# Four cross-attention layers on eight cores: scores of layers 1 to 3 as x times (query weights times keys)

## The chip, the cores and the metric

The kernel runs on all 8 cores of one Trainium2 chip, with one program and different data on each. A core takes 2 of the 16 batches (`CB` = 2) and nothing passes between cores. The metric is the device time in microseconds of the slowest core. The engines of a core are called as in the profile: PE (TensorE, matrix products), PEld (its weight loads), ACT (ScalarE), DVE (VectorE), POOL (GpSimd) and SP (the queue that issues most transfers).

## What is computed

Four layers of cross attention, each with a residual, on `x` of 16 x 256 tokens x 256 channels and a context of 77 keys x 512 channels per batch. Layer 0 has 16 heads of 16 channels, four of them sharing one key head, and a root-mean-square norm ahead of its queries. Layers 1 to 3 are alike, with 16 heads of 64 channels:

```
q = x @ Wq; k = ctx @ Wk; v = ctx @ Wv          # per head: q 256x64, k and v 77x64
logits = q @ k.T / 8 + col_bias                 # col_bias: -20 on some tokens' columns, by two masks
out = softmax(logits) @ v
x = x + out @ Wo + bo
```

All of it is float32. The order in which `x @ Wq @ k.T` is multiplied is what the change is about.

## The kernel before

Channels stand on partitions: `x[:, c, token]` has 128 channels in each of two tiles `c`. A layer's work for one core is 8 steps `k`, numbered by `where(k)`: batch `b`, half of the heads `m` (8 heads, four pairs of two heads) and half of the tokens `q` (128 tokens). One step is `score` (logits of 128 tokens x 8 heads x 77 keys in two banks of PSUM, called `scores`), `shift` on DVE (row maximum, L804, and subtraction, L809), `exponents` on ACT (L715), `totals` on DVE (sum L816, reciprocal L818), `normalise` on POOL (L942, L945), `turn` (transposes on PE, L548), and after each second step `rest` (L555) and `attend` (L596, probabilities times `u`, where `u` is values times output weights).

The matrix products of a layer that prepare the steps are jobs: `k` and `v` (four each, two head pairs at a time, L450: 8 products of 154 key columns, float32), `q` (eight, two head pairs and one batch at a time, L463: 12 products of 256 columns), `u` (L479) and `u_rest` (L493). Every job, and every `turn` and `rest`, writes to one of three PSUM banks (`work`, `WORK` = 3) in rotation. Job number n may start when job n-3 has been read out:

```
def begin(step):
    n = JOB[step]
    if n >= WORK:
        emptied(BY_JOB[n - WORK])
```

ACT reads a job first and then DVE (semaphores `hi_done` and `lo_done`). Each engine goes through the one list `ORDER`, written out by `program_order` (the table `fill`: jobs ahead of a step's `exp` and `norm`, jobs behind them) and `last_steps`, and never out of turn.

PE multiplies in two ways. A float32 product is two instructions in the trace. A product of `F32R` tiles is one, but coarser, so an operand is split into a rounded part (`hi`, by ACT) and the remainder (`lo`, by DVE or POOL), and three products are added: hi x hi, hi x lo, lo x hi. Before the change the query weights are split (`wq_hi` by ACT, L703; `wq_lo` by POOL, L957), and `x` (`x_hi` L719, `x_lo` L962), and `q_job` (L463) multiplies them so; its result goes to `q_sb` by ACT (L695) and DVE (L796). `score` then takes the two heads of a pair in the two halves of PE's 128 rows (64 channels each): two penalty products of 308 columns (L532), and eight float32 products of 77 columns with the queries as weights (L536).

The sizes of a layer's transfers: four chunks of `wkv`, `wq` and `wo`, 1 MB each, in SP's queue (L374, L385, L390).

Of the kernel before, what the change touches and what calls it, by code (L numbers as in the profile page):

```python
# [27 lines left out]
P = 128  # L28
# [38 lines left out]
def program_order():  # L67
# [15 lines left out]
    def q(l, b, *couples):  # L83
        return [(l, "q", (b, i)) for i in couples]

    def fill(l, k):

        if l == LAYERS:
            return [], []
        if l == 0:  # L90
            return [
                ([], some(0, "q0", 1) + some(0, "v0", 0)),
                ([], some(1, "k", 0)),
                ([], some(1, "k", 1)),
                ([], some(1, "k", 2) + some(1, "wq", 0)),
                ([], some(1, "k", 3) + some(1, "wq", 1)),
                ([], some(1, "v", 0)),
                ([], some(1, "v", 1)),
                (some(1, "v", 2), q(1, 0, 0, 1) + some(1, "v", 3)),
            ][k]  # L100
        if l == LAYERS - 1:
            return [
                ([], u(l - 1, 1, 1) + q(l, 0, 2, 3)),
                (some(l, "v", 1), some(l, "v", 2)),
                ([], u(l, 0, 0)),
                (some(l, "v", 3), q(l, 1, 0, 1) + some(l, "u_rest", 0)),
                ([], u(l, 0, 1)),
            ][k]
        n = l + 1
        return [  # L110
            ([], q(l, 0, 2, 3)) if l == 1 else ([], u(l - 1, 1, 1) + q(l, 0, 2, 3)),
            ([], some(l, "u_rest", 0)) if l == 1 else (some(l, "v", 1), some(l, "v", 2, 3)),
            ([], u(l, 0, 0)) if l == 1 else ([], u(l, 0, 0) + some(l, "u_rest", 0)),
            (some(n, "k", 0), some(n, "k", 1) + q(l, 1, 0, 1)) if l == 1 else (some(n, "k", 0), q(l, 1, 0, 1)),
            ([], u(l, 0, 1) + q(l, 1, 2, 3) + some(n, "wq", 0)),
            (some(n, "k", 2), some(n, "wq", 1)) if l == 1 else (some(n, "k", 1), some(n, "k", 2) + some(n, "wq", 1)),
            ([], u(l, 1, 0) + some(l, "u_rest", 1)),
            (some(n, "k", 3), q(n, 0, 0, 1) + some(n, "v", 0)),
        ][k]
# [36 lines left out]
def last_steps(l):  # L156
# [5 lines left out]
    def u(m):  # L162
# [3 lines left out]
        step("scores", 5) + step("q", (1, 2), (1, 3)) + step("turn", 3) + step("rest", 1) + step("exp", 5)  # L166
        + step("norm", 5)
# [8 lines left out]
JOBS = ("q0", "k0", "v0", "turn0", "pv0", "q", "k", "v", "u", "u_rest", "turn", "rest")  # L176
# [11 lines left out]
def build(nc, keys_in, queries_in, values_in, wkv, wq, wo, masks, tokens, out_dram):  # L188
    with ExitStack() as ctx:
# [19 lines left out]
        wq_sb = sb("wq_sb", [P, CT, PAIRS * P])  # L209
        wq_hi = sb("wq_hi", [P, CT, PAIRS * P], F32R)  # L210
        wq_lo = sb("wq_lo", [P, CT, PAIRS * P], F32R)
# [8 lines left out]
        kt = [sb(f"kt{n}", [P, PAIRS, KEYS]) for n in range(2)]  # L220
        vt = sb("vt", [P, PAIRS, KEYS])
        vr = sb("vr", [P, PAIRS, CB, SLOT])
        q_sb = sb("q_sb", [P, PAIRS, TOK])

        q_words = q_sb[:].rearrange("p j t -> p (j t)")
        k0d = q_words[:, 0:2 * CB * BFLAT].rearrange("p (m b n) -> p m b n", m=2, b=CB)
        q0_sb = q_words[:, 2 * CB * BFLAT:2 * CB * BFLAT + 2 * TOK].rearrange("p (m t) -> p m t", m=2)
        k0_sb = o0[:, 0, 0:2 * SK].rearrange("p (m n) -> p m n", m=2)
        v0_pad = sb("v0_pad", [P, CB, KVH0, PAD])
        u_hi = sb("u_hi", [P, CB, 2 * HT, C], F32R)  # L230
        u_lo = sb("u_lo", [P, CB, 2 * HT, C], F32R)
# [9 lines left out]
        with ExitStack() as first_layer:  # L241
            pT0 = [first_layer.enter_context(nc.sbuf_tensor(f"pT0_{n}", [P, 2 * HT, SQ], F32)) for n in range(2)]
        pT_hi, pT_lo = [], []
        for n in range(2):
            pT_hi.append(sb(f"pT_hi{n}", [P, HT, SQ], F32R))
            pT_lo.append(sb(f"pT_lo{n}", [P, HT, SQ], F32R))

# [16 lines left out]
        row_at = sb("row_at", [P, 3, 4])  # L264
# [37 lines left out]
        wq_hi_done = sem("wq_hi_done")  # L302
        wq_lo_done = sem("wq_lo_done")
# [43 lines left out]
        def parts(l, kind, i, pT, u, xp):  # L347
# [5 lines left out]
            if kind == "u_rest":  # L353
                return u[:, i, HP::HT, :], pair_of(bank(step))
            if kind == "turn":
# [11 lines left out]
        def _(sp):  # L367
# [31 lines left out]
        def _(pe):  # L399
# [54 lines left out]
            def q_job(l, b, i):  # L454
                out = begin((l, "q", (b, i)))

                pe.wait_ge(wq_lo_done, CT * l)
                pe.wait_ge(x_lo_done, (l - 1) * CB + b + 1)
                for t in range(2):
                    j = 2 * i + t  # L460
                    for c in range(CT):
                        for n, (wp, xp) in enumerate(((wq_hi, x_hi), (wq_hi, x_lo), (wq_lo, x_hi))):
                            last = nc.tensor.matmul(out[:, t * SQ:(t + 1) * SQ], wp[:, c, j * P:(j + 1) * P],  # L463
                                                    xp[:, c, tokens_of(b)], start=(c == 0 and n == 0),
                                                    stop=(c == CT - 1 and n == 2))
                last.then_inc(filled, 1)
# [40 lines left out]
            def score(l, k):  # L507
# [7 lines left out]
                elif k % QT == 0:  # L515

                    pe.wait_ge(lo_done, max(SECOND[l, "q", (b, 2 * m + 1)], SECOND[l, "k", 2 * m + 1]) + 1)
# [8 lines left out]
                halves = [slice(s * HD, (s + 1) * HD) for s in range(2)]  # L526
                if l == 0:
                    for s, rows in enumerate(halves):
                        last = nc.tensor.matmul(out[s], q0_sb[rows, m, ts], k0d[rows, m, b, :], start=True, stop=True)
                else:  # L530
                    for s, rows in enumerate(halves):
                        nc.tensor.matmul(out[s], penalty[rows, q * P:(q + 1) * P], key_is[rows, l - 1, :],  # L532
                                         start=True, stop=False)
                    for t in range(HP):
                        for s, rows in enumerate(halves):
# [77 lines left out]
            for l, kind, i in ORDER:  # L613
# [10 lines left out]
                elif kind == "q":  # L624
                    q_job(l, *i)
# [21 lines left out]
        def _(act):  # L647
# [31 lines left out]
            def first_keys(l, i):  # L679
                nc.scalar.mul(kt[l % 2][:, 2 * i, :], bank((l, "k", i))[:, 0:KEYS], SCALE).then_inc(hi_done, 1)  # L680

            def hi_part(l, kind, i):
                dst, src = parts(l, kind, i, pT_hi, u_hi, x_hi)
                nc.scalar.copy(dst, src).then_inc(hi_done, 1)  # L684

            def first_half(l, kind, i):
# [4 lines left out]
                elif kind == "q0":  # L691
                    ins = nc.scalar.copy(q0_sb[:, i, 0:SQ], ps[:, 0:SQ])
                else:
                    b, i = i
                    ins = nc.scalar.copy(q_sb[:, 2 * i, tokens_of(b)], ps[:, 0:SQ])  # L695
                ins.then_inc(hi_done, 1)

            def wq_hi_part(l, c):
                act.wait_ge(wq_in, 16 * l)
                if l > 1:  # L700

                    act.wait_ge(filled, JOB[l - 1, "q", (1, COUPLES - 1)] + 1)
                nc.scalar.copy(wq_hi[:, c, :], wq_sb[:, c, :]).then_inc(wq_hi_done, 1)  # L703
# [18 lines left out]
            for half in range(2):  # L722
                rows = slice(half * HD, half * HD + 4)
                act.dma_start(mrow[rows], masks).then_inc(mask_in, 16)
                act.dma_start(tok[rows].rearrange("p l k -> p (l k)"), tokens).then_inc(mask_in, 16)
# [10 lines left out]
            for l, kind, i in ORDER:  # L736
                if kind in JOBS:
# [5 lines left out]
                    elif kind in ("k0", "q0", "q"):  # L743
# [9 lines left out]
                elif kind == "wq":  # L753
                    wq_hi_part(l, i)
# [6 lines left out]
        def _(dve):  # L761
# [17 lines left out]
            def second_keys(l, i):  # L779
                nc.vector.tensor_scalar(kt[l % 2][:, 2 * i + 1, :], bank((l, "k", i))[:, KEYS:2 * KEYS], SCALE, None,  # L780
                                        ALU.mult).then_inc(lo_done, 1)

            def lo_part(l, kind, i):
                dst, src = parts(l, kind, i, pT_lo, u_lo, x_lo)
                hi, _ = parts(l, kind, i, pT_hi, u_hi, x_hi)
                nc.vector.tensor_tensor(dst, src, hi.bitcast(F32), ALU.subtract).then_inc(lo_done, 1)  # L786

            def second_half(l, kind, i):

                ps = bank((l, kind, i))[:, SQ:2 * SQ]  # L790
                if kind == "q0":
                    dst = q0_sb[:, i, SQ:2 * SQ]
                else:
                    b, i = i
                    dst = q_sb[:, 2 * i + 1, tokens_of(b)]
                nc.vector.tensor_copy(dst, ps).then_inc(lo_done, 1)  # L796
# [46 lines left out]
            def mask_parted():  # L843
# [3 lines left out]
                dve.wait_ge(mask_in, 16 * 4)  # L847
# [38 lines left out]
            for l, kind, i in ORDER:  # L886
# [5 lines left out]
                elif (l, kind, i) in SECOND:  # L892
# [5 lines left out]
                    elif kind in ("q0", "q"):  # L898
                        second_half(l, kind, i)
                        if (kind, i) == ("q0", 0):  # L900
# [23 lines left out]
        def _(pool):  # L924
# [65 lines left out]
            for kind, (first, apart) in enumerate(((0, 2), (1, 2), (0, 1))):  # L990
                at = row_at[:, kind, :].rearrange("p (a b) -> p a b", a=2)
# [94 lines left out]
```

## Time and profile before

| | us |
|---|---|
| runs of the kernel before (three), median | 252.22 (251.69 to 252.72) |
| the profiled execution, its own time | 253.28 |
| span of its slowest core, from the first to the last instruction | 251.5 |
| spans of the eight cores | 248.1 to 251.5 |
| PE busy | 233.6 (93%) |
| DVE busy | 155.9 (62%) |
| ACT busy | 96.6 (38%) |
| POOL busy | 74.8 (30%) |

The profiled execution took 1.06 us more than the median, and 1.8 us of it lie outside the span. Busy time counts every record to its modelled end; records of PE overlap, so the pace of a stream of products is read from the time between starts or from the chain of waits, and not from the mean length of a record.

### The profile page before, as it was taken

What the parts mean: (1) busy time and instruction counts of PE and PEld (TensorE: products, weight loads), DVE (VectorE), ACT (ScalarE), POOL (GpSimd) and SP (SyncE); (2) the same over time, 40 slices, a digit from 0 to 9 for tenths busy, and PEclk for the clock granted to TensorE, in tenths of its full rate; (3) what the DMA queues carried; (4) which work ended last, traced back from release to release, by engine and by line L of the source; (5) the groups of instructions that cost most, each with busy time, mean ns of one, the idle gap of its engine ahead of it and who ended that gap; (6) DMA issues with size and microseconds to landing.
All of it is one profiled execution on the core that took longest, in us unless ns stands there. A gap on an engine that the chain in (4) does not pass through costs nothing.

```text
span 251.5 us, 5207 instructions; the slowest of 8 cores (248.1 to 251.5 us)
## 1 busy us (share of the span) xinstructions
PE 233.6 (93%) x2152; PEld 202.2 (80%) x2152; DVE 155.9 (62%) x300; ACT 96.6 (38%) x212; POOL 74.8 (30%) x124
## 2 busy tenths in 40 slices
PE   1999996999989999999999999999999999999795
PEld 0568773979858889879899698896998978887694
DVE  0159899463578456785566575466754758668861
ACT  2324653243445324453232432544333324325430
POOL 5223364121224223642202231354312132222220
PEclk9999998599999999999999999999999999999999
DMA  6980417032600400004037600040224000000101
GB/s 157 301 304 3 167 53 285 16 154 65 272 0 3 167 3 0 3 0 169 5 163 233 270 3 0 3 167 3 89 82 167 3 0 0 3 0 4 42 3 42
DMA packets 3655, 21.37 MB, mean 85 GB/s; under 512 B 424, under 2 KB 944, under 8 KB 1328
## 3 DMA queue, kind: packets, MB, share of 16 engines
q1 hardware_dynamic: 3600, 21.03, 24.0%
q8 instruction: 17, 0.28, 0.4%
q14 instruction: 6, 0.05, 0.1%
q10 hardware_dynamic: 32, 0.01, 0.0%
HBM read 20.51 MB, written 0.52 MB: 84 GB/s over the span
## 4 chain that ended last, share of the span: by engine, by line
PE 77%; DVE 14%; ACT 3%; DMA 2%; issue 1%; POOL 1%; DVEq 0%; ACTq 0%
PE out_ps L596 18%; PE work L450 17%; PE work L463 14%; PE scores L536 8%; PE work L479 5%; PE work L548 3%; PE scores L532 3%; DVE ex L809 3%; DVE total L816 3%; DVE top L804 2%; DMA k_words<-keys_in 2%; PE work L428 2%; DVE u_lo L786 2%; PE work L555 1%; PE work L576 1%
## 5 line engine op out<-in xcount | busy, mean ns | idle before, releaser
L942 POOL TENSOR_TENSOR probs<-ex,recip 128x512 f32<-128x512 f32 x24 | 25.4, 1060 | 111.6 <-DVE recip L818 111.6
L450 PE MATMUL work<-k_words,wkv_sb 128*128 128x154 f32 x384 | 57.2, 305 | 0.3 <-DVE kt L780 0.3
L450 PEld LDWEIGHTS work<-k_words,wkv_sb 128*128 128x128 f32 x384 | 53.1, 195 | 3.2 <-issue 1.2
L596 PE MATMUL out_ps<-pT_hi,u_hi 128*128 128x256 f32 x120 | 35.2, 294 | 0.0
L816 DVE TENSOR_REDUCE total<-ex 128x8 f32<-128x616 f32 x32 | 25.4, 794 | 14.0 <-ACT ex L715 11.7
L596 PE MATMUL out_ps<-pT_lo,u_hi 128*128 128x256 f32 x120 | 33.9, 283 | 0.0
L596 PE MATMUL out_ps<-pT_hi,u_lo 128*128 128x256 f32 x120 | 33.9, 282 | 0.0
L786 DVE TENSOR_TENSOR u_lo<-work,u_hi 128x512 fp32r<-128x512 f32 x30 | 19.3, 680 | 15.8 <-ACT u_hi L684 15.8
L463 PE MATMUL work<-x_hi,wq_hi 128*128 128x256 f32 x96 | 28.5, 297 | 0.6 <-ACT vr L676 0.6
L715 ACT ACTIVATE ex<-ex 128x616 f32<-128x616 f32 x24 | 17.2, 718 | 29.2 <-DVE ex L809 29.1
L804 DVE TENSOR_REDUCE top<-scores 128x8 f32<-128x616 f32 x32 | 25.3, 789 | 4.0 <-PE scores L536 3.4
L809 DVE TENSOR_TENSOR ex<-scores,top 128x616 f32<-128x616 f32 x32 | 25.6, 800 | 3.1
L463 PE MATMUL work<-x_hi,wq_lo 128*128 128x256 f32 x96 | 27.1, 282 | 0.0
L463 PE MATMUL work<-x_lo,wq_hi 128*128 128x256 f32 x96 | 27.1, 282 | 0.0
L536 PE MATMUL scores<-kt,q_sb 64*128 64x77 f32 x384 | 24.3, 266 | 0.0
L596 PEld LDWEIGHTS out_ps<-pT_hi,u_hi 128*128 128x128 f32 x120 | 22.9, 191 | 1.5 <-issue 0.8
L684 ACT CAST u_hi<-work 128x512 fp32r<-128x512 f32 x30 | 16.2, 587 | 20.4 <-PE work L479 19.7
L536 PEld LDWEIGHTS scores<-kt,q_sb 64*128 64x128 f32 x384 | 24.0, 187 | 0.0
L786 DVE TENSOR_TENSOR pT_lo<-work,pT_hi 128x512 fp32r<-128x512 f32 (+1 forms) x36 | 20.4, 595 | 5.9 <-ACT pT_hi L684 5.8
L596 PEld LDWEIGHTS out_ps<-pT_lo,u_hi 128*128 128x128 f32 x120 | 22.9, 191 | 0.0
L596 PEld LDWEIGHTS out_ps<-pT_hi,u_lo 128*128 128x128 f32 x120 | 22.9, 191 | 0.0
L684 ACT CAST pT_hi<-work 128x512 fp32r<-128x512 f32 (+1 forms) x36 | 17.5, 518 | 7.9 <-PE work L548 7.0
(97 smaller groups left out, 336.7 us busy)
## 6 DMA issues: line engine op xcount, KB each, us to landing
wkv_sb<-wkv SPq DMA_DIRECT2D x12, 1024.0 KB, 5.5
wq_sb<-wq SPq DMA_DIRECT2D x3, 1024.0 KB, 8.6
wo_sb<-wo SPq DMA_DIRECT2D x3, 1024.0 KB, 4.9
q_words<-queries_in SPq DMA_DIRECT2D x1, 769.0 KB, 7.5
out<-q_words SPq DMA_DIRECT2D x4, 128.0 KB, 1.8
k_words<-keys_in SPq DMA_DIRECT2D x1, 436.0 KB, 4.8
v_words<-values_in SPq DMA_DIRECT2D x1, 387.0 KB, 8.5
mrow<-masks ACTq DMA_DIRECT2D x2, 4.0 KB
```

Source lines behind the costliest of these rows:

```text
L450: last = nc.tensor.matmul(out[:, j * KEYS:(j + 1) * KEYS], wkv_sb[n % 2][:, e, at:at + P], ctx_sb[:, e, :], start=(e == 0), stop=(e == ET ...
L463: last = nc.tensor.matmul(out[:, t * SQ:(t + 1) * SQ], wp[:, c, j * P:(j + 1) * P], xp[:, c, tokens_of(b)], start=(c == 0 and n == 0), sto ...
L479: last = nc.tensor.matmul(out[swapped][at:at + MAIN, i * C:(i + 1) * C], vt[rows, j, b * SK:b * SK + MAIN], wo_sb[rows, j, :], start=True, ...
L536: last = nc.tensor.matmul(out[s][:, t * SK:(t + 1) * SK], q_sb[rows, m * HP + t, ts], kt[l % 2][rows, m * HP + t, b * SK:(b + 1) * SK], st ...
L596: last = nc.tensor.matmul(out_ps[:, c, :], up[:, b, m * HT + t, cs], pp[s % 2][:, t, :], start=(m == 0 and c == 0 and t == 0 and i == 0), ...
L684: nc.scalar.copy(dst, src).then_inc(hi_done, 1)
L715: nc.scalar.activation(e, e, ACT.Exp).then_inc(exped, 1)
L786: nc.vector.tensor_tensor(dst, src, hi.bitcast(F32), ALU.subtract).then_inc(lo_done, 1)
L804: nc.vector.tensor_reduce(t, s, AX.X, ALU.max).then_inc(maxed, 1)
L809: nc.vector.tensor_tensor(ex[n % 3][:].rearrange("p (a h n) -> p a h n", a=2, n=SK), s, t.unsqueeze(3).to_broadcast((P, 2, HH // 2, SK)), ...
L816: nc.vector.tensor_reduce(total[n % 2][:], heads(ex[n % 3][:]), AX.X, ALU.add).then_inc(totalled, 1)
L942: nc.gpsimd.tensor_tensor(main, e[:, :, :, 0:MAIN], r.unsqueeze(3).to_broadcast((P, HP, 2, MAIN)), ALU.mult)
```

## The change

In layers 1 to 3 the logits are formed as `x @ (Wq k^T)`. A new job `g` multiplies a head's query weights (64 channels of the head x 256 channels of x, stored transposed) by its keys; the result, 256 channels x 77 keys per head and batch, is split into `g_hi` and `g_lo`. `score` multiplies `x_hi` and `x_lo` by it over two channel tiles. The `q` jobs, `q_sb`, and the split of the query weights are gone.

```
 def fill(l, k):                       # layers 1 and 2, n = l + 1
-            ([], q(l, 0, 2, 3)) if l == 1 else ([], u(l - 1, 1, 1) + q(l, 0, 2, 3)),
-            ([], some(l, "u_rest", 0)) if l == 1 else (some(l, "v", 1), some(l, "v", 2, 3)),
-            ([], u(l, 0, 0)) if l == 1 else ([], u(l, 0, 0) + some(l, "u_rest", 0)),
-            (some(n, "k", 0), some(n, "k", 1) + q(l, 1, 0, 1)) if l == 1 else (some(n, "k", 0), q(l, 1, 0, 1)),
-            ([], u(l, 0, 1) + q(l, 1, 2, 3) + some(n, "wq", 0)),
...
+            ([], g(l, 2)) if l == 1 else ([], u(l - 1, 1, 1) + g(l, 2)),
+            (some(l, "v", 1), g(l, 3) + some(l, "v", 2)),
+            ([], u(l, 0, 0)),
+            (some(l, "v", 3), some(l, "u_rest", 0) + some(n, "k", 0)),
+            ([], u(l, 0, 1)),
+            (some(n, "k", 1), g(n, 0) + some(n, "k", 2)),
             ([], u(l, 1, 0) + some(l, "u_rest", 1)),
-            (some(n, "k", 3), q(n, 0, 0, 1) + some(n, "v", 0)),
+            (some(n, "k", 3), g(n, 1) + some(n, "v", 0)),
...
+            def g_jobs(l, i, c):
+                out = [begin((l, "g", (i, c, s))) for s in range(2)]
+                pe.wait_ge(lo_done, SECOND[l, "k", i] + 1)
+                if i == 0 and c == 0:
+                    pe.wait_ge(wq_in, 16 * l)
+                for t in range(2):
+                    j = 2 * i + t
+                    for s in range(2):
+                        rows = slice(s * HD, (s + 1) * HD)
+                        last = nc.tensor.matmul(out[s][:, t * KEYS:(t + 1) * KEYS], wq_sb[rows, j, c * P:(c + 1) * P],
+                                                kt[rows, j, :], start=True, stop=True)
+                        if t == 1:
+                            last.then_inc(filled, 1)
...
             def score(l, k):
-                    for s, rows in enumerate(halves):
-                        nc.tensor.matmul(out[s], penalty[rows, q * P:(q + 1) * P], key_is[rows, l - 1, :],
+                    for s in range(2):
+                        nc.tensor.matmul(out[s], penalty[:, q * P:(q + 1) * P], key_is[:, l - 1, :],
                                          start=True, stop=False)
-                    for t in range(HP):
-                        for s, rows in enumerate(halves):
-                            last = nc.tensor.matmul(out[s][:, t * SK:(t + 1) * SK], q_sb[rows, m * HP + t, ts],
-                                                    kt[l % 2][rows, m * HP + t, b * SK:(b + 1) * SK],
-                                                    start=False, stop=(t == HP - 1))
+                    for c in range(CT):
+                        for n, (xp, gp) in enumerate(((x_hi, g_hi), (x_hi, g_lo), (x_lo, g_hi))):
+                            for s in range(2):
+                                last = nc.tensor.matmul(out[s], xp[:, c, ts],
+                                                        gp[:, c, b, m, s].rearrange("p t n -> p (t n)"),
+                                                        start=False, stop=(c == CT - 1 and n == 2))
...
                 # SP's queue, per layer
-                for n in range(2):
-                    load_chunk(l, n)
+                load_chunk(l, 0)
                 if l > 1:
-                    sp.wait_ge(wq_lo_done, CT * (l - 1))
+                    sp.wait_ge(filled, JOB[l - 1, "g", (COUPLES - 1, CT - 1, 1)] + 1)
                 sp.dma_start(wq_sb[:], wq[l - 1]).then_inc(wq_in, 16)
+                load_chunk(l, 1)
```

A `g` couple (two head pairs) is four jobs, numbered one behind another: for each of the two channel tiles `c`, one bank for each head `s` of the pairs. `hi_part` and `lo_part` read each of them (128 x 308). In layer 0 the table now has `g(1, 0)` and `g(1, 1)` in steps 3 and 5 and one `v` job in place of four; in layer 3 the jobs `v(3, 2)` and `v(3, 3)` stand in step 3 and `u(3, 0, 1)` in step 5. `kt` has one buffer in place of two, and two small transfers of the masks are gone.

PE's order in step 5 of layer 1 (L450 and L448 are k jobs of layer 2, L548 and L550 a turn, L596 attend). Before:

```order
L450 MATMUL work<-k_words,wkv_sb 128x154 [waits wkv_in1,lo_done]
L450 MATMUL work<-k_words,wkv_sb 128x154 x7
L548 MATMUL work<-ident,probs 128x128 [waits normed,lo_done]
L548 MATMUL work<-ident,probs 128x128 x3
L532 MATMUL scores<-key_is,penalty 128x308 [waits shifted,lo_done]
```

The same place of the changed kernel:

```order
L448 MATMUL work<-k_words,wkv_sb 128x154 [waits lo_done]
L448 MATMUL work<-k_words,wkv_sb 128x154 x7
L462 MATMUL work<-kt,wq_sb 128x154 [waits lo_done,wq_in]
L462 MATMUL work<-kt,wq_sb 128x154 x3
L462 MATMUL work<-kt,wq_sb 128x154 [waits lo_done]
L462 MATMUL work<-kt,wq_sb 128x154 x3
L448 MATMUL work<-k_words,wkv_sb 128x154 [waits wkv_in1,lo_done]
L448 MATMUL work<-k_words,wkv_sb 128x154 x7
L550 MATMUL work<-ident,probs 128x128 [waits normed,lo_done]
L550 MATMUL work<-ident,probs 128x128 x3
L533 MATMUL scores<-key_is,penalty 128x308 [waits shifted]
```

A couple of `g` stands between two k jobs, as two groups of four products; the second group has a wait on `lo_done` of its own, which is the read-out of the first group's first bank.

DVE's order at the same place of the changed kernel (before, no `g_lo` stands there):

```order
L792 TENSOR_REDUCE top<-scores 128x8 [waits scored]
L797 TENSOR_TENSOR ex<-scores,top 128x616 [waits maxed,normed]
L773 TENSOR_SCALAR kt<-work 128x154 [waits hi_done]
L804 TENSOR_REDUCE total<-ex 128x8 [waits exped]
L806 RECIPROCAL recip<-total 128x8 [waits totalled]
L779 TENSOR_TENSOR g_lo<-work,g_hi 128x2x2x77 [waits hi_done] x4
L773 TENSOR_SCALAR kt<-work 128x154 [waits hi_done]
L779 TENSOR_TENSOR pT_lo<-work,pT_hi 128x4x128 [waits hi_done]
```

The four reads of a couple stand behind the step's sum and reciprocal.

PE's order in step 0 of layer 2 of the changed kernel, behind an attend (L478 `u`, L557 `rest`):

```order
L478 MATMUL work<-wo_sb,vt 64x256 [waits lo_done]
L478 MATMUL work<-wo_sb,vt 64x256 x7
L462 MATMUL work<-kt,wq_sb 128x154 [waits lo_done]
L462 MATMUL work<-kt,wq_sb 128x154 x3
L462 MATMUL work<-kt,wq_sb 128x154 [waits lo_done]
L462 MATMUL work<-kt,wq_sb 128x154 x3
L550 MATMUL work<-ident,probs 128x128 [waits normed,lo_done]
L550 MATMUL work<-ident,probs 128x128 x3
L557 MATMUL work<-ident,probs 128x128 [waits lo_done]
L557 MATMUL work<-ident,probs 128x128
```

Before, 24 products of two `q` jobs (L463) stood between the `u` pair and the turn; now a `u` pair (two banks), four `g` jobs, a turn and a rest follow one another, each waiting for the job three ahead of it.

## Rows read from the trace of the kernel before

**Rows 1.** The page: busy time of the engines, and the chain that ended last.

```profile
PE 233.6 (93%) x2152; PEld 202.2 (80%) x2152; DVE 155.9 (62%) x300; ACT 96.6 (38%) x212; POOL 74.8 (30%) x124
...
PE 77%; DVE 14%; ACT 3%; DMA 2%; issue 1%; POOL 1%; DVEq 0%; ACTq 0%
```

**Rows 2.** Chain of waits, 105.7 to 123 us: start, length, engine and line, records.

```profile
105.71 1.03 PE work L479 x16
...
108.14 0.66 PE work L548 x4
...
110.36 2.30 PE work L450 x16
112.65 2.88 PE work L463 x24
115.53 2.10 PE work L450 x16
...
118.07 0.34 PE scores L532 x2
118.41 0.85 PE scores L536 x16
119.26 3.79 PE out_ps L596 x30
```

**Rows 3.** Waits of PE: for whom, us in total, times, longest.

```profile
PE work L479 <- DVE pT_lo L786: 2.7, 2, 1.6
PE work L576 <- DVE vr L776: 1.9, 1, 1.9
PE work L555 <- DVE u_lo L786: 1.3, 2, 0.8
PE scores L532 <- DVE q_sb L796: 1.2, 3, 0.5
```

**Rows 4.** Groups by shape: line, engine, operation, count, busy us, mean ns of one.

```profile
L684 ACT CAST pT_hi<-work 128x256 fp32r<-128x256 f32 x12 | 4.6, 379 | 0.6 <-PE work L555 0.6
L684 ACT CAST pT_hi<-work 128x512 fp32r<-128x512 f32 x24 | 14.0, 588 | 7.3 <-PE work L548 7.0
L786 DVE TENSOR_TENSOR pT_lo<-work,pT_hi 128x256 fp32r<-128x256 f32 x12 | 5.0, 413 | 0.0
L786 DVE TENSOR_TENSOR pT_lo<-work,pT_hi 128x512 fp32r<-128x512 f32 x24 | 16.4, 686 | 5.9 <-ACT pT_hi L684 5.8
L957 POOL TENSOR_TENSOR wq_lo<-wq_sb,wq_hi 128x1024 fp32r<-128x1024 f32 x6 | 14.2, 2371 | 8.3 <-ACT wq_hi L703 8.3
```

**Rows 5.** DVE in order of time, after the scores that ended at 110.36 and at 129.01 us.

```profile
114.45 0.20 DVE L818 RECIPROCAL recip<-total 128x8 f32<-128x8 f32 x1
...
133.29 0.20 DVE L818 RECIPROCAL recip<-total 128x8 f32<-128x8 f32 x1
```

**Rows 6.** A v job's read-out in order of time: its first piece (ACT), its last (DVE).

```profile
131.34 0.29 ACT L673 COPY vt<-work 128x154 f32<-128x154 f32 x1 [2.85 <-PE work L450]
...
132.14 0.29 DVE L776 COPY vr<-work 64x26 f32<-64x26 f32 x2
```

**Rows 7.** Chain of waits in layer 0: the first and the last piece before PE's.

```profile
16.88 0.82 ACT ex L713
...
41.90 0.30 DVE vr L776 x2
```

**Rows 8.** Busy time in 38 to 48 us and 233 to 238 us: PEclk is third from the end.

```profile
core 0: us, PE busy (x) PEld busy (x) DVE busy (x) ACT busy (x) POOL busy (x), PEclk, DMA share, GB/s
...
233.00:238.00 5.00, 3.47 (x23) 2.51 (x24) 3.48 (x7) 2.35 (x5) 1.52 (x3) 0.66 0.05 16
...
core 2: us, PE busy (x) PEld busy (x) DVE busy (x) ACT busy (x) POOL busy (x), PEclk, DMA share, GB/s
38.00:48.00 10.00, 8.11 (x48) 6.03 (x47) 7.59 (x12) 3.22 (x8) 4.04 (x3) 0.71 0.43 167
```

**Rows 9.** The page: transfers of `wq`, count, KB, us to landing.

```profile
wq_sb<-wq SPq DMA_DIRECT2D x3, 1024.0 KB, 8.6
```

More of the change, by code:

```diff
@@ L81, in u, with g @@
         return [(l, "u", (b, m, swapped)) for swapped in range(2)]
-    def q(l, b, *couples):
-        return [(l, "q", (b, i)) for i in couples]
+    def g(l, i):
+        return [(l, "g", (i, c, s)) for c in range(CT) for s in range(2)]
     def fill(l, k):
-        if l == LAYERS:
-            return [], []
         if l == 0:
@@ L165, in last_steps @@
     return (
-        step("scores", 5) + step("q", (1, 2), (1, 3)) + step("turn", 3) + step("rest", 1) + step("exp", 5)
-        + step("norm", 5)
+        step("scores", 5) + [(l, "u", (0, 1, swapped)) for swapped in range(2)] + step("turn", 3) + step("rest", 1)
+        + step("exp", 5) + step("norm", 5)
         + step("scores", 6) + step("turn", 4) + step("attend", (1, 0)) + step("exp", 6) + step("norm", 6)
@@ L175 @@
 ORDER = program_order()
-JOBS = ("q0", "k0", "v0", "turn0", "pv0", "q", "k", "v", "u", "u_rest", "turn", "rest")
+JOBS = ("q0", "k0", "v0", "turn0", "pv0", "k", "v", "g", "u", "u_rest", "turn", "rest")
 JOB = {step: n for n, step in enumerate(s for s in ORDER if s[1] in JOBS)}
@@ L218, in build @@
         x_lo = sb("x_lo", [P, CT, TOK], F32R)
-        kt = [sb(f"kt{n}", [P, PAIRS, KEYS]) for n in range(2)]
+        kt = sb("kt", [P, PAIRS, KEYS])
         vt = sb("vt", [P, PAIRS, KEYS])
         vr = sb("vr", [P, PAIRS, CB, SLOT])
[L223 to L227, printed above, removed]
+        g_hi = sb("g_hi", [P, CT, CB, 2, 2, HP, SK], F32R)
+        g_lo = sb("g_lo", [P, CT, CB, 2, 2, HP, SK], F32R)
         k0_sb = o0[:, 0, 0:2 * SK].rearrange("p (m n) -> p m n", m=2)
         v0_pad = sb("v0_pad", [P, CB, KVH0, PAD])
-        u_hi = sb("u_hi", [P, CB, 2 * HT, C], F32R)
-        u_lo = sb("u_lo", [P, CB, 2 * HT, C], F32R)
         row_is = sb("row_is", [P, HH])
@@ L354, in parts @@
                 return u[:, i, HP::HT, :], pair_of(bank(step))
+            if kind == "g":
+                i, c, s = i
+                return (g[:, c, :, i // 2, s, i % 2 * 2:i % 2 * 2 + 2, :].rearrange("p b t n -> p t b n"),
+                        bank(step)[:, 0:2 * KEYS].rearrange("p (t b n) -> p t b n", t=2, b=CB))
             if kind == "turn":
@@ L721, in _ @@
             act.wait_ge(masks_zeroed, 2)
[L722 to L725, printed above, removed]
+            act.dma_start(mrow[0:4], masks).then_inc(mask_in, 16)
+            act.dma_start(tok[0:4].rearrange("p l k -> p (l k)"), tokens).then_inc(mask_in, 16)
             act.wait_ge(ones_set, 1)
@@ L779, in second_keys @@
             def second_keys(l, i):
-                nc.vector.tensor_scalar(kt[l % 2][:, 2 * i + 1, :], bank((l, "k", i))[:, KEYS:2 * KEYS], SCALE, None,
+                nc.vector.tensor_scalar(kt[:, 2 * i + 1, :], bank((l, "k", i))[:, KEYS:2 * KEYS], SCALE, None,
                                         ALU.mult).then_inc(lo_done, 1)
             def lo_part(l, kind, i):
-                dst, src = parts(l, kind, i, pT_lo, u_lo, x_lo)
-                hi, _ = parts(l, kind, i, pT_hi, u_hi, x_hi)
+                dst, src = parts(l, kind, i, pT_lo, u_lo, g_lo)
+                hi, _ = parts(l, kind, i, pT_hi, u_hi, g_hi)
                 nc.vector.tensor_tensor(dst, src, hi.bitcast(F32), ALU.subtract).then_inc(lo_done, 1)
@@ L790, in second_half @@
                 ps = bank((l, kind, i))[:, SQ:2 * SQ]
[L791 to L796, printed above, removed]
+                nc.vector.tensor_copy(q0_sb[:, i, SQ:2 * SQ], ps).then_inc(lo_done, 1)
             def shift(l, k):
```

97 lines of the change are left out of this document (38 added, 59 removed).

## The prediction

> **What bounds the kernel now.** I read the page first: PE is busy 93% of the span and holds 77% of the chain that ended last [rows 1]. The chain in order of time then shows PE streams back to back through layers 1 to 3, with short pieces on ACT and DVE where a PSUM bank was not yet read out [rows 2]; PE's waits for others come to few microseconds in all [rows 3]. So the change is worth what it does to PE's streams, and to PE's waits, which are small now but need not stay so: DVE has to read every new bank. Layer 0 is different: from 16.9 to 42.2 us its chain is DVE's (with ACT's exponents between) and PE waits for it [rows 7].
>
> **Paces** [rows 2]. 24 products of 256 columns take 2.88 us, 0.120 each: 0.107 of columns at 2.4 GHz and 0.013 on top. A k or v job takes 2.10 us: 16 records of 154 columns, passed twice (0.128), 0.131 each. It takes 2.30 behind a product that used half of the rows: entering full-row work costs 0.20. So does the attend: 3.79 against 30 x 0.120 = 3.60. The two penalty products of 308 columns, side by side, take 0.34, of which 0.20 is again an entry: 0.14 for one stream of 308 columns (0.128 and the same 0.013).
>
> **The change on PE, streams only.**
> - The `q` jobs go: 288 x 0.120 = -34.6.
> - The scores of a step: now 0.34 + 0.85 = 1.19, 24 times, and 0.19 more at the 21 steps followed by full-row work: 32.6. Then 14 products of 308 columns on full rows, which enter and leave without a change of rows. No row shows such a product. Above it is bounded by the 0.142 of rows 2, below by the 0.131 of a k record, whose columns also take 0.128. I take 0.142, since only it is of this kind of product: 24 x 14 x 0.142 = 47.7, so +15.1. The lower end is 3.6 us less. The Trainium skill, "TensorE: Matmul & The Clock Gate", section "Back-to-back issue gap", puts a warm product at its columns over 2.4 GHz plus 2.5 ns; by it the term would be some 3.6 us smaller. The 256-column rows disagree (0.120 where it gives 0.109), so the rows decide.
> - The `g` jobs come: per couple 8 products of 154 columns in two halves of the rows, side by side as the 77-column ones are now (16 records in 0.85 could not be serial at 0.064 each). 8 x 0.131 = 1.05, 12 times: +12.6. If they were not side by side it is twice that.
> - Each couple changes rows twice, 0.20 and 0.20; behind a `u` pair (twice) the first is paid already: +4.4.
>
> Sum of streams: -2.5 us. Taken alone, the change would be a small gain.
>
> **The new waits.** A couple is four jobs in three banks, so its second half may start only when the first half's first bank has been read by ACT and then by DVE. For 128 x 308 I interpolate between 256 and 512 columns [rows 4]: ACT 0.42, DVE 0.47. The least the second half can wait, with both engines idle, is 0.16 to the end of the last product, 0.42, 0.47, about 0.11 for three handovers and 0.11 to load weights: 1.27. Most places are worse, since `g_lo` stands behind the step's sum and reciprocal.
> - *Behind a k or v job* (steps 5 and 7 of layers 1 and 2, step 1 of layers 1 to 3). Scores that ended at 110.36 had their reciprocal finished at 114.65, 4.3 later; with a v job, 129.01 and 133.49, 4.5 [rows 5]. The k job will end 0.2 earlier for want of an entry: 4.09 and 4.28. Add 0.41 for the first `g_lo`, 0.17 for handover and weights: 4.67 and 4.86. PE has finished the first half at 2.10 + 0.20 + 0.52 = 2.82. Wait 1.85 (4 places) and 2.04 (3): 13.5.
> - *Step 0 of layers 2 and 3*: `u`, `g`, `g`, turn, rest. The first half waits for the `u` pair's first bank, as the turn did at 108.14 [rows 2]: 106.74 to 108.14, and weights, 1.5. The second half waits 1.27, the rest 0.6 (1.27 less 0.2 and the turn's 0.44). 3.4, twice: 6.7. Where the `q` jobs stood no wait was seen: one of them, 1.44 long on PE, covered a read-out.
> - *Step 0 of layer 1*: no k job is in front, so the reciprocal ends 3.75 after the scores and PE is ready at 1.8: 2.5, and 0.6 at the turn behind: 3.1.
> - *`u_rest` right behind the last v job*, three layers: 0.16 to the product's end, then from ACT's start at 131.34 to DVE's end at 132.43 is 1.09 [rows 6], and handover: 1.3 each, 3.9.
> - *Rest behind a `u` pair and a turn*, without `q` in between: 0.8 as in rows 3's longest for L555, three places, and 0.4 more where `u_rest` has left: 2.8.
> - *Step 2 of layer 3*, where `score` waits for the last `g_lo` with only a turn in front: 1.0.
> - *Gone*: the scores' waits for `q_sb`, -1.2 [rows 3].
>
> Together +29.8.
>
> **Layer 0.** DVE, which sets its pace, reads 8 more banks, 0.40 each back to back, and one v job less of that stretch: +3.2. Of PE's work hidden there, five k and v jobs (10.5) become three and two `g` couples (9.2): +1.3. Together +4.5.
>
> **At nothing**: `wq_hi` and `wq_lo` go from ACT and POOL (14.2 us on POOL [rows 4]), which idle longer than that; if POOL were late, probabilities would be, and it gains instead. `x_lo` is needed by the scores of steps 0 and 4, later than by the `q` jobs now. `wq` moves ahead of the second chunk in SP's queue and waits for the previous layer's last `g`, in step 1; it is wanted in step 5, four steps of 8 us or more later, and takes 8.6 us to land [rows 9]. The second chunk stands behind it, but its own wait for the last v job is later. The tail from step 5 of layer 3 trades `q` for `u` and keeps its end.
>
> **The clock.** On core 2 PE sat idle for 1.9 us ahead of L576 at 42.25 [rows 3] and the granted clock over 38 to 48 us is 0.71 [rows 8]: about 6 us at 1.2 GHz. Core 0 fell at the other place, ahead of L479 in the last layer, where core 2 waited 1.6 [rows 3]: 0.66 over 233 to 238 us, 3.4 us at the lower level. Over both places the same views show 6 of 16 core passages with a drop; one of 3.4 us costs PE 1.7. The new kernel has ten places in layers 1 to 3 where PE stands some 1.9 us or more within a few microseconds. At half of them: 5 x 1.7 = +8.5. The bounds are none, and all ten with some lasting longer: 0 and +18. The skill's same page, section "A second HAM failure mode: psum-queue depth-cycling", says that a kernel which cycles PSUM banks so that PE idles briefly between groups keeps falling to the half clock and back; the rows here agree in kind, and the term would be near its upper bound by it.
>
> **Sum.** -2.5 + 29.8 + 4.5 + 8.5 = +40.3 on the profiled execution, 253.28 to 293.6. Against the median, 252.22 (1.06 lower), 292.5: I forecast **293 us**.
>
> **Rivals.**
> 1. *The waits come, the clock stays.* For it: five of eight cores kept the clock at each place. 252.2 + 31.8 = 284, or 280 with the shorter product; range 277 to 286. Chance 0.28.
> 2. *The clock falls nearly everywhere*: 294 to 303 and beyond, by the upper bound. Beyond 304: 0.08.
> 3. *The other side: the second half of a couple does not wait*, because the read-out of the first bank is over when PE gets there (L462, second call). Then the streams decide: -2.5 - 3.6 with the short product, and 246 us. It would need new waits under 4 us in all, 0.3 a couple, where ACT and DVE need 0.9 for one bank even idle. Against it also: rows 2 show PE held 0.4 by a `u` bank with less in front. Chance 0.02.
> 4. *The halves of a pair are not multiplied side by side*, so that the change does not bring the product it promises: +12.6, partly inside waits: 300 to 305. Against it: the 77-column pairs. Chance 0.02.
>
> **How the numbers follow.** Forecast 0.60 (286 to 304), rivals 0.28, 0.08, 0.02, 0.02. The range joins the forecast with the first rival down to where the short product, the unchanged clock and waits a tenth smaller meet (252.2 + 31.8 - 3.6 - 3.0 = 277.4) and up to 304: **278 to 304**. 0.5%, about 1.3 us, is what a measurement can tell from no change. Faster 0.02 (rival 3), same 0.01 (rival 3 with half the waits), slower 0.97.
>
> **What would show it.** Right: PE's waits list names `g` (L462) for DVE `g_lo`, about 25 us in all, 1.3 to 2.6 each; L538 products start 0.142 apart (0.131 if I am wrong there) with no entry on either side; 96 x 2 records of L462 in pairs; PE's share near 80%; the granted clock at its lower level several times per core. Wrong: PE busy still over 90%, waits for `g_lo` below 5 us in total, or DVE pieces absent from the chain of layers 1 to 3.

## The result, and the profile after

| | before | after |
|---|---|---|
| median of the runs, us | 252.3 (251.69 to 252.72) | 297.34 (297.15 to 298.85) |
| ratio to before, with its interval | | 1.180 (1.175 to 1.186) |
| spans of the eight cores, us | 248.1 to 251.5 | 289.2 to 295.5 |
| mean granted clock of a core | 0.984 to 0.992 | 0.924 to 0.947 |

The change costs 45.0 us. The forecast was 293 with a range of 278 to 304. One execution each of the runs e5, e7 and e8 below, and some of the kernel before, had the cores of one die at a mean clock of 0.81 to 0.85 and took some 30 us longer (305.14, 272.07 and 311.03 us); the medians include such executions, and the ratios leave them out.

The page of the changed kernel: busy time, the granted clock in 40 slices, the chain that ended last, and three costly groups.

```profile
span 295.5 us, 4858 instructions; the slowest of 8 cores (289.2 to 295.5 us)
PE 249.6 (84%) x1960; PEld 215.3 (73%) x1960; DVE 164.8 (56%) x324; ACT 99.2 (34%) x230; POOL 60.8 (21%) x118
...
PEclk9999685997799999989997999999988779999999
...
PE 73%; DVE 13%; ACT 6%; issue 3%; DMA 2%; POOL 1%; DVEq 0%; SPq 0%; ACTq 0%
...
L462 PE MATMUL work<-kt,wq_sb 64*128 64x154 f32 x192 | 22.2, 353 | 25.9 <-DVE g_lo L779 15.2
...
L779 DVE TENSOR_TENSOR g_lo<-work,g_hi 128x308 fp32r<-128x308 f32 x48 | 20.4, 466 | 16.2 <-ACT g_hi L691 16.1
...
L691 ACT CAST g_hi<-work 128x308 fp32r<-128x308 f32 x48 | 17.5, 418 | 25.1 <-PE work L462 25.1
```

Against [rows 1], PE is busy 84% in place of 93%, and has 16 us more of busy time with fewer records. The clock row shows one reason: it has a digit of 8 or less in eleven of 40 slices. The `g` products (L462) are 22 us of work with 26 us of idle time in front of them. Reading a bank of 128 x 308 takes ACT 0.42 and DVE 0.47, as interpolated from [rows 4].

PE's waits on the same core (for whom, us in total, times, longest).

```profile
PE work L462 <- DVE g_lo L779: 15.2, 9, 2.1
PE work L462 <- ACT g_hi L691: 7.2, 3, 2.8
...
PE work L557 <- DVE u_lo L779: 4.1, 5, 0.8
PE work L492 <- DVE vr L769: 3.8, 3, 1.3
PE work L462 <- DVE u_lo L779: 2.9, 2, 1.4
...
PE scores L533 <- DVE g_lo L779: 0.8, 1, 0.8
```

The waits of [rows 3] were tenths of a microsecond, and two or three longer ones. Here `g` alone waits 25 us. Of the three waits put down to `g_hi`, two are in layer 0.

The chain in steps 5 to 7 of layer 1: the same place as [rows 2].

```profile
110.25 0.81 DVE total L804
...
111.08 0.20 DVE recip L806
111.28 0.35 DVE g_lo L779
...
111.72 0.80 PE work L462 x8
112.52 2.30 PE work L448 x16
114.82 0.44 PE work L550 x4
115.25 0.29 PE scores L533 x2
115.55 1.70 PE scores L538 x12
117.24 3.59 PE out_ps L598 x30
...
126.28 2.11 PE work L448 x16
...
130.83 1.31 PE work L462 x8
132.13 3.41 PE work L448 x16
```

Twelve score products take 1.70, so 0.142 each; with the two of the penalty (0.29) a step's scores take 1.99. The attend behind them takes 3.59 where it was 3.79, and the k job at 126.28 takes 2.11 where [rows 2] have 2.30: full rows are entered for free behind full rows, and for 0.20 behind `g` (112.52). The new path is at the top: sum, reciprocal, first `g_lo`, and only then the second half of the couple. At 132.13 a v job, two steps later, takes 3.41. The windows of this core around it (PEclk is the third number from the end):

```profile
core 0: us, PE busy (x) PEld busy (x) DVE busy (x) ACT busy (x) POOL busy (x), PEclk, DMA share, GB/s
109.20:113.50 4.30, 2.58 (x25) 2.21 (x25) 2.57 (x7) 2.27 (x6) 1.53 (x3) 1.00 0.70 248
...
125.00:131.00 6.00, 4.28 (x36) 3.91 (x36) 4.64 (x10) 1.85 (x5) 1.82 (x2) 1.00 0.21 68
131.00:134.40 3.40, 3.40 (x17) 3.09 (x17) 0.98 (x3) 0.73 (x2) 0.99 (x3) 0.50 0.46 193
134.40:140.00 5.60, 5.60 (x46) 5.60 (x45) 2.90 (x6) 1.29 (x5) 0.00 (x0) 1.00 0.00 0
```

The couple ahead of that v job took 1.31 for its second half, where 0.80 stands at 111.72. PE had stood for 1.7 us before 130.83; from 131.0 it ran 3.4 us at 1.2 GHz, and then at 2.4 GHz again. Behind the wait of 1.7 us that ended at 111.72 the clock stayed. So each place may cost its wait and then 1.7 us more, and does not always.

**Where the 45 us are.** The program is cut at the starts of the first row maximum (`top`) of each layer. Core 4 of the kernel before never fell to 1.2 GHz there, but had three stretches of 3.7 to 4.9 us at 0.81 in layers 1 and 2, which cost it about 1.5 us; the run e3_busy_wait (below) has the same work as the changed kernel with PE kept busy in the `g` waits, and its core 1 never left 2.4 GHz. From one row maximum to the next, e3 and the changed kernel on a core whose clock stayed agree within 0.1 us (10.01 and 10.05 in step 5 of layer 1), so the repeated products add no time of their own. The windows of busy time, layer 0 to layer 3, of the kernel before and of e3; then the first and the last layer of the changed kernel on its slowest core (columns as above):

```profile
core 4: us, PE busy (x) PEld busy (x) DVE busy (x) ACT busy (x) POOL busy (x), PEclk, DMA share, GB/s
14.00:58.00 44.00, 41.28 (x318) 33.44 (x322) 33.89 (x67) 20.94 (x47) 16.97 (x16) 1.00 0.40 135
58.00:115.50 57.50, 55.09 (x543) 48.18 (x540) 37.20 (x70) 23.80 (x49) 19.44 (x28) 0.98 0.20 71
115.50:183.20 67.70, 66.42 (x626) 60.09 (x626) 41.64 (x83) 25.22 (x58) 19.46 (x28) 0.98 0.27 94
183.20:248.60 65.40, 59.49 (x584) 52.92 (x583) 41.78 (x80) 22.62 (x50) 13.49 (x25) 1.00 0.07 25
```

```profile
13.60:54.20 40.60, 38.27 (x298) 30.28 (x302) 31.17 (x64) 19.82 (x42) 12.29 (x14) 1.00 0.32 113
54.20:126.30 72.10, 68.08 (x577) 60.50 (x570) 43.06 (x87) 25.80 (x64) 14.77 (x26) 1.00 0.21 74
126.30:203.90 77.60, 71.89 (x607) 64.87 (x606) 45.73 (x91) 26.17 (x64) 14.78 (x26) 1.00 0.23 82
203.90:276.40 72.50, 61.50 (x535) 54.78 (x533) 43.14 (x81) 23.14 (x52) 13.49 (x25) 1.00 0.06 23
```

```profile
13.80:61.50 47.70, 42.21 (x274) 32.17 (x278) 31.22 (x63) 19.85 (x42) 12.33 (x14) 0.82 0.27 99
...
218.90:295.50 76.60, 63.42 (x516) 56.47 (x514) 43.37 (x81) 23.23 (x52) 13.52 (x25) 0.93 0.06 22
```

At the full clock the change costs -3.4 us in layer 0 and +14.6, +9.9 and +7.1 in the others: 28 us, and with the 1.5 us of core 4's stretches at 0.81 taken out some 29.5. The slowest core adds 19 (295.5 less 276.4) by its clock, where the slowest core before had some 4.4 (251.5 less 248.6 less 1.5): some +15. The two make up the 44 by which the longest span grew; as they are taken from the same spans, this sum is no test of them.

The clock of core 0 was at its lower level in nine stretches, two in layer 0 and seven at `g` couples of layers 1 to 3. Six of the nine lasted 3.4 us, like the one at 131.0. The other three lasted 6.8, 10.2 and 6.8 us; the last two of them (same core and columns):

```profile
42.20:52.40 10.20, 9.56 (x49) 7.19 (x50) 5.32 (x10) 2.98 (x6) 2.27 (x2) 0.50 0.00 1
...
226.60:233.40 6.80, 6.66 (x29) 6.03 (x30) 2.32 (x6) 1.70 (x4) 0.00 (x0) 0.50 0.15 65
```

### The profile page after: what moved, and what is told of

It is laid out like the page before. It is cut to its first block, busy times and chain, and to the rows that moved or that the text cites. A ratio compares the mean times of both kernels' runs of the same rounds, so it can differ in the third digit from the quotient of the medians.

```text
span 295.5 us, 4858 instructions; the slowest of 8 cores (289.2 to 295.5 us)
## 1 busy us (share of the span) xinstructions
PE 249.6 (84%) x1960; PEld 215.3 (73%) x1960; DVE 164.8 (56%) x324; ACT 99.2 (34%) x230; POOL 60.8 (21%) x118
## 4 chain that ended last, share of the span: by engine, by line
PE 73%; DVE 13%; ACT 6%; issue 3%; DMA 2%; POOL 1%; DVEq 0%; SPq 0%; ACTq 0%
PE work L448 19%; PE scores L538 15%; PE out_ps L598 15%; PE work L462 5%; PE work L478 4%; PE work L550 3%; DVE total L804 3%; PE scores L533 3%; PE work L567 3%; DMA q_words<-queries_in 2%; DVE u_lo L779 2%; DVE ex L797 2%; DVE top L792 2%; DVE g_lo L779 2%; ACT u_hi L691 2%
## 5 line engine op out<-in xcount | busy, mean ns | idle before, releaser
L448 PE MATMUL work<-k_words,wkv_sb 128*128 128x154 f32 x384 | 62.4, 321 | 0.0
L448 PEld LDWEIGHTS work<-k_words,wkv_sb 128*128 128x128 f32 x384 | 58.5, 211 | 4.4 <-issue 4.2
L462 PE MATMUL work<-kt,wq_sb 64*128 64x154 f32 x192 | 22.2, 353 | 25.9 <-DVE g_lo L779 15.2
L462 PEld LDWEIGHTS work<-kt,wq_sb 64*128 64x128 f32 x192 | 16.2, 213 | 31.1 <-DVE g_lo L779 17.0
L598 PE MATMUL out_ps<-pT_hi,u_hi 128*128 128x256 f32 x120 | 34.3, 286 | 0.0
L779 DVE TENSOR_TENSOR g_lo<-work,g_hi 128x308 fp32r<-128x308 f32 x48 | 20.4, 466 | 16.2 <-ACT g_hi L691 16.1
L691 ACT CAST g_hi<-work 128x308 fp32r<-128x308 f32 x48 | 17.5, 418 | 25.1 <-PE work L462 25.1
L538 PE MATMUL scores<-g_hi,x_hi 128*128 128x308 f32 x96 | 22.8, 321 | 0.0
L538 PE MATMUL scores<-g_lo,x_hi 128*128 128x308 f32 x96 | 22.5, 318 | 0.0
```

Of the source, the lines that this page charges most:

```text
L448: last = nc.tensor.matmul(out[:, j * KEYS:(j + 1) * KEYS], wkv_sb[n % 2][:, e, at:at + P], ctx_sb[:, e, :], start=(e == 0), stop=(e == ET ...
L462: last = nc.tensor.matmul(out[s][:, t * KEYS:(t + 1) * KEYS], wq_sb[rows, j, c * P:(c + 1) * P], kt[rows, j, :], start=True, stop=True)
L538: last = nc.tensor.matmul(out[s], xp[:, c, ts], gp[:, c, b, m, s].rearrange("p t n -> p (t n)"), start=False, stop=(c == CT - 1 and n == 2))
L598: last = nc.tensor.matmul(out_ps[:, c, :], up[:, b, m * HT + t, cs], pp[s % 2][:, t, :], start=(m == 0 and c == 0 and t == 0 and i == 0), ...
```

## The experiments

The theory: the second half of each couple waits for the read-out of the first, and these waits, coming within a few microseconds of each other, make the clock fall. The rivals: the new products are slower themselves; or the waits cost little and the clock's falls have another cause. The notation of the edits is that of the table `fill`.

**e1_split.** The two halves of a couple are parted by a k or v job, in steps 1, 5 and 7 of layers 1 and 2.

```
-            (some(l, "v", 1), g(l, 3) + some(l, "v", 2)),
+            (some(l, "v", 1), gh(l, 3, 0) + some(l, "v", 2) + gh(l, 3, 1)),
...
-            (some(n, "k", 1), g(n, 0) + some(n, "k", 2)),
+            (some(n, "k", 1), gh(n, 0, 0) + some(n, "k", 2) + gh(n, 0, 1)),
...
-            (some(n, "k", 3), g(n, 1) + some(n, "v", 0)),
+            (some(n, "k", 3), gh(n, 1, 0) + some(n, "v", 0) + gh(n, 1, 1)),
```

> The changed kernel (297.3 us) with the second half of a g couple moved behind the k or v job that followed it, in steps 1, 5 and 7 of layers 1 and 2. Theory (the second half waits for the read-out of the first bank, 1.9 to 2.1 us each): six of those waits go, some 12 us; the k, v or turn now behind a half waits 0.3 to 0.5 us for its own bank in about ten places, and there are two more changes of rows at each of six places, 2.4 us; so 4 to 5 us less from waits, and with fewer waits near 2 us the clock falls about half as often, 5 to 8 us less: 285 to 289 us. Rival (the g jobs cost by their products, the waits are covered by other work anyway): 2.4 us more, about 300.

Measured 286.17 (281.86 to 287.32), ratio 1.139 (1.129 to 1.149): 11.2 us less than the changed kernel by the medians, and in the expected range. The profiled execution is the shortest, 281.86, so its clock is better than the median's. Its waits:

```profile
PE work L465 <- DVE g_lo L782: 4.1, 3, 2.1
...
PE work L553 <- DVE vr L772: 1.8, 4, 0.5
...
PE scores L536 <- DVE g_lo L782: 1.3, 3, 0.8
```

`g_lo` falls from nine waits to three, 11 us less; some come back at the turn and the scores behind. So the waits are what the theory says, and a job between two groups that share a bank hides them. The clock of this execution is better too, 0.962 to 0.982 a core.

**e2_g_first.** The couple of these steps goes ahead of the step's `exp` and `norm`, so that `g_lo` stands before the sum and reciprocal in DVE's list: `(some(n, "k", 1) + g(n, 0), some(n, "k", 2))`, and so in steps 1 and 7.

> The changed kernel with the g couple of steps 1, 5 and 7 moved ahead of the step's exp and norm, so that ACT and DVE read the g banks before the exponents and the row sums. Theory: the seven waits of 1.85 to 2.05 us become the bare chain, about 1.3 us, 5 us less, and such short waits seldom lower the clock (1.05 us waits near 69 us never did before): another 3 to 8 less, 285 to 290 us. Rival (the place in DVE's queue does not matter, the chain of ACT and DVE alone sets the wait): 297.

Measured 284.81 (280.54 to 286.2), ratio 1.121 (1.103 to 1.138), at the lower end of what was expected. The nine waits stay, and shrink:

```profile
PE work L462 <- DVE g_lo L779: 9.5, 9, 1.1
```

From 15.2 to 9.5 us, the longest from 2.1 to 1.1: what is left is the read-out of one bank by two idle engines, 0.2 us under the 1.27 that the prediction took as the least. The spans of its cores differ by 9 us (274.1 to 283.2), so its time shows that 11 to 17 us are gained, and nothing finer.

**e3_busy_wait.** The same waits, but PE repeats products of the second half's first head into that head's own bank, which is free, while it waits for the bank of the second head: two or three pairs of them a couple, which the couple's own products then overwrite. Nothing else changes.

```
-                out = [begin((l, "g", (i, c, s))) for s in range(2)]
+                out = [begin((l, "g", (i, c, 0)))]
...
+                if c == 1:
+                    for _ in range(AGAIN[l, i]):
+                        for t in range(2):
+                            nc.tensor.matmul(out[0][:, t * KEYS:(t + 1) * KEYS], wq_sb[0:HD, 2 * i + t, c * P:(c + 1) * P],
+                                             kt[0:HD, 2 * i + t, :], start=True, stop=True)
+                out.append(begin((l, "g", (i, c, 1))))
```

> The changed kernel, where PE repeats the products of the second half's first head two or three times (0.52 us each) while it waits for the bank of the second head; the results are the same values. Theory (the waits have a second price, the granted clock that falls behind them): the waits stay as long, PE is not idle in them, the clock falls less often; of some 15 us that the lower clock costs on the slowest core 8 to 12 come back: 285 to 290 us. Rival (the lower clock costs nothing, since PE waits anyway): 297 to 299.

Measured 283.73 (283.62 to 284.2), ratio 1.126 (1.118 to 1.133): 13.6 us faster than the changed kernel, with more products, and with every half couple where it stood in the order. The lower end of what was expected was passed. Step 7 of layer 1 on core 1, the place that stood at 128 to 135.5 us above, in the chain of waits:

```profile
118.96 1.84 PE work L462 x12
120.80 0.62 PE work L469 x7
121.42 2.30 PE work L449 x16
```

Where PE stood 1.7 us it now does 1.84 of repeated products (L462 here), and the couple and the v job behind it run at the full pace (2.30, not 3.41). The mean granted clock is 0.976 to 1.000 on the eight cores (0.924 to 0.947 without). This separates wait from clock: the standing engine, not the `g` products, is what brings the clock down. Waits at other places are left (`u_rest`, rests), and so are falls on five of the eight cores.

**e4_half_rows.** The penalty products of the scores go back to half of the rows each, side by side, on the changed kernel; the products of the logits stay on full rows.

```
-                        nc.tensor.matmul(out[s], penalty[:, q * P:(q + 1) * P], key_is[:, l - 1, :],
+                        rows = slice(s * HD, (s + 1) * HD)
+                        nc.tensor.matmul(out[s], penalty[rows, q * P:(q + 1) * P], key_is[rows, l - 1, :],
...
```

The lines left out set up the masks in both halves of the rows, as before the change.

> The changed kernel with the two penalty products of a step on half of the rows each, side by side, as before the change. Theory (a change between half and full rows costs 0.20 us, full-row products of 308 columns 0.142): per step one entry and one exit more, one product less, 0.26 us, 24 times: 6 us more, 303 us. Rival (changing rows costs nothing and a product less is a gain): 294.

Measured 304.42 (302.95 to 305.58), ratio 1.207 (1.199 to 1.215): +7.1 on 297.34, where some 6 were expected. Its chain has

```profile
118.85 0.34 PE scores L534 x2
119.19 1.89 PE scores L539 x12
```

where the changed kernel has 0.29 and 1.70: 0.24 a step, 24 times, 5.8 us, though it does one product of 308 columns less one after another. A change of rows costs 0.20 on the way in and again on the way out, as the prediction had it.

**e8_rest_moved.** e3 and one more edit: in step 3 of layers 1 and 2 the k job comes ahead of `u_rest`, which stood right behind the last v job whose result it multiplies.

```
-            (some(l, "v", 3), some(l, "u_rest", 0) + some(n, "k", 0)),
+            (some(l, "v", 3), some(n, "k", 0) + some(l, "u_rest", 0)),
```

> e3 (products repeated in the waits, 283.7 us) with one more edit: u_rest of layers 1 and 2 stands behind the next k job. Theory: the two waits of 1.27 us at u_rest are covered by a k job of 2.10, nothing else moves: 2.5 us less, 281.2 us. Rival (the 1.27 us only moves to the next job that needs a bank): 283 to 284.

Measured 279.76, ratio 1.106 (1.100 to 1.111), 4.0 us under e3, where 2.5 were expected. `u_rest`'s waits for `vr` go from three (3.8 us) to one:

```profile
PE work L499 <- DVE vr L776: 1.3, 1, 1.3
```

Two waits of 1.27 are gone, 2.5 us. The rest of the 4.0 may be falls of the clock that went with them (the lowest clock of a core is 0.988 here and 0.976 in e3's profiled execution); that was not shown apart.

**e5_first_busy_rest.** e2, e3 and e8 together.

> The changed kernel with three edits together: g ahead of exp and norm (as in e2), the products repeated in the waits (as in e3, twice, three times at the first three couples), and u_rest of layers 1 and 2 behind the next k job. Theory: the parts add, since each takes another wait or its second price: 297.3 less 13.5 (e3), 5 (the shorter waits that e2 gave ahead of the clock) and 2.5 (two waits of 1.27 us at u_rest): 275 to 279 us. Rival (the lower clock and the waits are one and the same cost, so e2 and e3 overlap fully): 284 less 2.5, about 281 to 283.

Measured 276.53, ratio 1.091 (1.084 to 1.098), inside the expected 275 to 279; spans of the profiled execution 269.5 to 273.0, and seven of eight cores at a mean clock of 0.998 or more. Three cures of one place each add up, and 24 us over the kernel before remain.

**e6_before_order and e7_after_order.** The products of the kernel before, and those of the changed one, each with an order that is written as one list, in place of `program_order`. In it scores of one step, jobs, turns and attends of others alternate so that PE has work between two groups that need the same bank, and the v, k and `g` jobs come where that is so. Steps 6 and 7 of layer 1 in e6:

```
-ORDER = program_order()
+TABLE = """
...
+1:scores:6 1:x_parts:0 1:exp:6 1:norm:6
+1:scores:7 2:v:2 1:exp:7 2:q:0,0 2:v:3 1:turn:4 2:q:0,1 1:norm:7 1:turn:5 2:q:0,2 1:rest:2
...
+ORDER = from_table()
```

and in e7:

```
+1:scores:6 1:turn:5 2:g:1,0 1:exp:6 1:norm:6 1:attend:1,1 1:rest:2 1:result:0 1:u:1,0 1:x_parts:0
+1:scores:7 1:u:1,1 2:k:2 2:g:1,1 1:exp:7 1:attend:2,0 2:k:3 2:g:2,0 1:attend:2,1 2:g:2,1 1:norm:7 2:v:0 2:v:1
```

> The kernel before with all its products and splits, and another order of the work: a table worked out so that between two groups of products that need the same bank PE has other work. Theory (what the change lost it lost in waits for banks; the kernel before has some 9 us of PE idle of its own after 14 us, part of it in layer 0, and the changes between half and full rows, which an order can join): 237 to 245 us. Rival (the order before is bound by the products alone): 250 to 253.

> The changed kernel, products unchanged, with its order of work written in the same way: the halves of a g couple lie apart, with attends, k and v jobs between. Theory (streams alone are 2.5 us less than before, waits and the clock are the whole loss): 243 to 255 us, faster than the changed kernel by over 40 and near or under the kernel before; against e6, which has the same freedom, up to 10 slower since g still needs DVE 48 times. Rival (the g jobs and the longer scores products cost as such): 275 or more.

e6 measured 236.92 (235.57 to 237.78), ratio 0.936 (0.931 to 0.941); e7 242.56, ratio 0.959 (0.954 to 0.964). Both beat the kernel before and lie just under the lower end of what was expected (237 and 243), and e6 is the fastest of all. The page and the waits of PE in e7:

```profile
PE 230.6 (96%) x1960; PEld 199.7 (83%) x1960; DVE 161.6 (67%) x324; ACT 99.8 (42%) x230; POOL 60.6 (25%) x118
```

```profile
PE work L511 <- DVE pT_lo L828: 0.2, 1, 0.2
PE work L616 <- DVE g_lo L828: 0.2, 1, 0.2
```

The same products that cost 297 us with 25 us of waits of `g` and half-clock stretches take 242.6 with 0.4 us of waits, once the inputs have landed, and a clock of 0.998 to 1.000. So the slowness of the changed kernel is its order and not its arithmetic. But between these two orders the new products still lose 5.6 us to the old ones; that each order is the best of its kind is not shown. The chain of e7 shows a part of it:

```profile
121.30 0.73 PE work L511 x8
122.03 2.30 PE work L497 x16
124.33 0.72 PE work L511 x8
125.05 0.48 PE scores L582 x2
```

A half couple alone takes 0.73 where its eight records are 0.52, and what follows pays 0.20 too (2.30 for a k job, 0.48 for penalties of 0.29). To avoid waits the halves stand apart, so this comes for 24 halves and not for 12 couples: up to 9.6 us in place of the 4.4 in the prediction's sum (less where a half couple stands next to other half-row work). -2.5 then becomes +2.7 at most. The other 2.9 us were not placed.

## Why the prediction held, and where it did not

The direction and the mechanism held: the streams of PE are near even, and the order puts a read-out between the halves of each couple.

- **Streams.** 0.142 for a score product, no entry on either side, `g` in pairs: as predicted. The rows say 1.70 for twelve score products. The Trainium skill ("TensorE: Matmul & The Clock Gate", section "Back-to-back issue gap") puts a warm product by itself, not one in a stream with its weight loads, at its columns over 2.4 GHz plus 2.5 ns, which is 0.131 for 308 columns; the rows disagree. What the sum missed is the second half of a couple: behind its wait it takes 0.80 (111.72), where 0.52 was counted, ten times in layers 1 to 3: 2.8.
- **Waits behind a k or v job**: 1.85 and 2.04 predicted, 1.73 and 2.08 measured. **`u_rest`**: 1.3, and 1.27. **Rest behind a `u` pair**: 0.8, and 0.8, at five places in place of three. **Step 0 of layers 2 and 3**: 1.4 for the first half (1.5) and 1.0 for the second (1.27). **Step 0 of layer 1**: 2.3 (2.5). **Scores of step 2, layer 3**: 0.8 (1.0) on cores 0 and 3, 0.3 on the others. The waits that were put behind these at a turn or rest (0.6 each) came as 0.4 at one place, or not. In layers 1 to 3 PE's waits sum to 32.1 us on core 0, and to 6.4 on core 4 of the kernel before: +25.7, and 29.8 was predicted. The term was some 4 us too large.
- **Layer 0: this step failed in its size.** It had +4.5 on top of the streams. On an undisturbed core the stretch is 3.4 shorter. By the streams three v jobs (6.3) left it for layer 1, while two couples replace two `q` jobs; so 2.9 of the 4.5 are there (-6.3 + 2.9 = -3.4). The 6.3 are then in layers 1 to 3: +3.8 of streams, +25.7 of waits, 29.5 of the 31.6 measured, or of some 33 with the 1.5 of core 4's stretches at 0.81. The 3.5 left over are in the main the 2.8 above.
- **The clock: this term was mis-sized.** Ten places, half of them falling, 1.7 each: +8.5. Measured, some +15, towards the upper bound of 18. The price of one fall (3.4 us at the lower level) was right for six of core 0's nine; the other three lasted 6.8 to 10.2 us. The clock fell at seven of the ten places, not at five, and twice in layer 0 as well (0.82 over its stretch), where the term had none. The chance taken at each place, half, was drawn from a kernel with one wait in many microseconds. The Trainium skill, "TensorE: Matmul & The Clock Gate", section "A second HAM failure mode: psum-queue depth-cycling", says that a kernel whose PE idles briefly between groups as it cycles through PSUM banks swings between the two clocks. The trace agrees: e3 fills the idling, and the mean clocks go from 0.924 to 0.947 up to 0.976 to 1.000.
- So 293 came near 297 partly by luck, with errors that cancel in part: 4.1 too much for waits and 1.6 too much for layer 0, against some 6 too little for the clock and the 3.5 that the streams lacked.
- **Rivals.** 297 lies in the band of rival 2 (294 to 303), and the clock behaved more like it than like the forecast's half of the places. Rival 1 (the clock stays, 284) is what e3 makes on purpose, and it would have been less, about 278 by e3's undisturbed core and the 1.8 us outside the span. Rival 3 (no waits, 246) is not this kernel, but e7 shows its state, at 242.6. Rival 4 fell: eight records of a half couple take 0.73 with the entry of 0.20 in it; one after another they would be 1.05 alone.

## What to carry to other kernels

Count, for each new product group, the banks in rotation and the jobs between it and the job whose bank it takes: a change that is even in PE's streams can cost a sixth of the time if a group needs the bank its own first half has just filled. Price a PE wait of 1 to 2 us at itself plus what the clock takes behind it; with several waits near each other, reckon with the fall at most of them (seven of ten here). Whether a fourth bank in the rotation would save what the order saves was not tried. And before judging a form of arithmetic, let both forms have an order made for them: here that turned +45 us into +5.6, and an order alone gave 16 us on the old products.

## What the hardware showed unexpectedly

Doing useless products was faster than waiting: e3 has the length of its waits filled with repeats and gained 13.6 us. Cores with identical waits differ by up to 6 us in span (289.2 to 295.5), and the order of spans is that of their mean clock (0.947 for the shortest, 0.924 for the longest). A wait of 1.7 us was followed by 3.4 us at 1.2 GHz at one place (131.0) and by none at another (111.72) of the same core.
